# Moving two level-0 masks on VectorE to directly behind the product that they read

## The diff under test

On VectorE the two level-0 masks of a head now both stand between `matrix_A` and `full_output_1`. Before, the first chunk's stood behind `full_output_1` and the second chunk's behind `matrix_M`, `add` and the last-level mask. Because the two are now adjacent, one semaphore `s_n0` counts both, and `s_nP` counts only levels 1 to 6. The wait of `matrix_A` on the masks of the head before becomes one wait. To keep the number of semaphores, two signals at the end of the run (`s_tT`, `s_tB`) are merged.

```diff
--- before.py
+++ after.py
@@ -549,10 +549,10 @@
         s_b1 = sem("bias_only_in_psum")
         s_b1s = sem("bias_only_summed")
         s_facc = sem("expert_out_added")
-        s_tT = sem("gates_transposed")
+        s_tT = sem("gates_bias_transposed")
+        s_n0 = sem("neg_P_level0_ready")
         s_tc = sem("gates_copied")
         s_tj = sem("bias_only_joined")
-        s_tB = sem("bias_transposed")
         s_tcb = sem("bias_copied")
         s_to = sem("tail_in_psum")
         s_ffn = sem("ffn_complete")
@@ -653,7 +653,7 @@
 
             for back, level, other in P_bank_before[ch][k]:
                 if 0 <= x.j - back < NJ:
-                    ready(nc.tensor, s_nP[other], (x.j - back) * NLEV + level)
+                    ready(nc.tensor, s_nP[other], (x.j - back) * (NLEV - 1) + level - 1)
                     return
 
         def drive(step):
@@ -1049,7 +1049,7 @@
             def tail_bias(x):
 
                 if x.j == 2 * NE - 1:
-                    act.wait_ge(s_tB, 1)
+                    act.wait_ge(s_tT, 2)
                     a.copy(biasr, tail_b[:, 0:H]).then_inc(s_tcb, 1)
 
             def tail_silu(x):
@@ -1166,8 +1166,7 @@
                 spare(dve, s_Ah, x.j)
                 spare(dve, s_Al, x.j)
                 if x.j:
-                    dve.wait_ge(s_nP[0], (x.j - 1) * NLEV + 1)
-                    dve.wait_ge(s_nP[1], (x.j - 1) * NLEV + 1)
+                    dve.wait_ge(s_n0, 2 * x.j)
                 for w in range(2):
                     ins = v.tensor_tensor(four(A32)[:, w], sims[:, :, 0, :], four(Eb)[:, w], ALU.mult)
                 ins.then_inc(s_A, 1)
@@ -1201,7 +1200,8 @@
                         new = new.rearrange("p w (b s c) -> p w b s c", s=2, c=1 << k)[:, :, :, 0, :]
                     else:
                         new = new.rearrange("p w (b c) -> p w b c", c=HALF)
-                v.tensor_tensor(new, src, mk.unsqueeze(1).to_broadcast(wide), ALU.mult).then_inc(s_nP[ch], 1)
+                v.tensor_tensor(new, src, mk.unsqueeze(1).to_broadcast(wide), ALU.mult) \
+                    .then_inc(s_nP[ch] if k else s_n0, 1)
 
             def residual(x, ch):
 
@@ -1499,12 +1499,12 @@
                 at_lag(3, mask, 6, 0)
                 at_lag(6, branches)
                 at_lag(2, matrix_A)
+                at_lag(2, mask, 0, 0)
+                at_lag(2, mask, 0, 1)
                 at_lag(4, full_output_1)
-                at_lag(2, mask, 0, 0)
                 at_lag(2, matrix_M)
                 at_lag(5, add)
                 at_lag(3, mask, 6, 1)
-                at_lag(2, mask, 0, 1)
                 at_lag(1, own_gates)
                 at_lag(1, columns)
                 at_lag(1, bias_sum)
@@ -1682,7 +1682,7 @@
                     pe.wait_ge(s_tj, 1)
                     for h in range(KH):
                         last = nc.tensor.transpose(tail_b[:, h * P:(h + 1) * P], biasT[:, h, :], ident[:])
-                    last.then_inc(s_tB, 1)
+                    last.then_inc(s_tT, 1)
 
             def tail_out(x):
 
@@ -1750,8 +1750,10 @@
 
             def level_X(x, k, ch):
 
-                ready(pe, s_nP[ch], x.j * NLEV + k)
-                if k == 0:
+                if k:
+                    ready(pe, s_nP[ch], x.j * (NLEV - 1) + k - 1)
+                else:
+                    ready(pe, s_n0, 2 * x.j + ch)
                     spare(pe, s_X[ch], x.j * NLEV)
                     mm(b_X[:, ch].rearrange("p a w t -> p (a w t)"), id16[:, 0:P], id16[:],
                        start=True, stop=False, skip_group_check=True)
```

## What the kernel has to compute

```python
def step(state, inp):
    q_t, k_t, v_t, b_t, d_t = inp
    state = state * d_t[..., None, None]
    Sk = jnp.einsum('bhi,bhij->bhj', k_t, state)
    delta = (v_t - Sk) * b_t[..., None]
    state = state + jnp.einsum('bhi,bhj->bhij', k_t, delta)
    o = jnp.einsum('bhi,bhij->bhj', q_t, state)
    return (state, o)
state, o = jax.lax.scan(step, state0, (tm(q), tm(kk), tm(v), tm(beta), tm(decay)))
...
y = o * jax.nn.silu(zz)
y = y * jax.lax.rsqrt(jnp.mean(y * y, axis=-1, keepdims=True) + 1e-06) * norm_w
out = jnp.einsum('btv,ov->bto', y.reshape(B, T, VDIM), W_out)
```

## Baseline

| what | value |
|---|---|
| times of the kernel before | 425.49, 440.57 and 440.93 us (median 440.57) |
| the profiled execution's own time | 425.73 us |
| its span on the slowest core (core 1) | 423.8 us |
| spans of the eight cores | 418.0 to 423.8 us |
| granted TensorE clock, mean of a core | 0.944 to 0.965 |
| busy: TensorE, VectorE, ScalarE, GpSimd | 373.3, 351.2, 338.9, 309.5 us (88%, 83%, 80%, 73%) |
| chain that ended last | TensorE 60%, issue 13%, ScalarE 8%, VectorE 8%, DMA 7%, GpSimd 3% |

### Its profile

One profiled execution on the slowest core, in us unless ns is written; L12 is line 12 of the kernel. 1 busy time (PEld: TensorE's weight loads), 2 busy tenths in 40 slices (PEclk: granted clock), 3 DMA queues, 4 the chain that ended last, 5 costly groups with the idle time before them and its releaser, 6 DMA issues.

```text
span 423.8 us, 11956 instructions; the slowest of 8 cores (418.0 to 423.8 us)
## 1 busy us (share of the span) xinstructions
PE 373.3 (88%) x4170; PEld 320.2 (76%) x4170; DVE 351.2 (83%) x932; ACT 338.9 (80%) x867; POOL 309.5 (73%) x336
## 2 busy tenths in 40 slices
PE   2628789798999999999999999999999999897764
PEld 1426577587888888898888888888888788785652
DVE  3697788698999999998989898989899899876433
ACT  1895657588989898989898989898989998966451
POOL 3846896667999799988998998889888855424210
PEclk9956969699999999999999999999999999999885
DMA  8649998646397766958595858484849100000000
GB/s 186 224 106 215 274 234 216 168 136 146 56 200 163 174 165 162 178 136 178 142 196 133 181 149 189 128 185 140 198 134 204 27 2 4 2 0 2 2 0 26
DMA packets 16426, 56.79 MB, mean 134 GB/s; under 512 B 1864, under 2 KB 6256, under 8 KB 12400
## 3 DMA queue, kind: packets, MB, share of 16 engines
q1 hardware_dynamic: 10288, 40.82, 33.3%
q0 software_dynamic: 6080, 15.21, 22.5%
HBM read 70.93 MB, written 0.29 MB: 168 GB/s over the span
## 4 chain that ended last, share of the span: by engine, by line
PE 60%; issue 13%; ACT 8%; DVE 8%; DMA 7%; POOL 3%; SPq 1%; ACTq 0%; POOLq 0%; DVEq 0%
PE b_shared L1552 8%; PE b_shared L1590 6%; PE b_shared L1576 6%; PE b_X L1759 5%; DMA decay_rows<-decay_scratch 5%; PE b_shared L1848 4%; PE b_shared L1564 4%; PE b_shared L1811 3%; DVE conv L1125 3%; PE b_P L1747 2%; PE b_shared L1732 2%; DMA weights_raw<-in_wattn 2%; PE b_s L1793 2%; PE b_shared L1705 2%; PE b_s L1827 1%
## 5 line engine op out<-in xcount | busy, mean ns | idle before, releaser
L1125 DVE SCALAR_TENSOR_TENSOR conv<-b_shared,conv_w,conv 128x255 f32<-128x255 f32 (+2 forms) x192 | 82.9, 473 | 9.4 <-ACT conv L867 8.9
L75 POOL TENSOR_TENSOR expert_lo<-weights_raw,expert_hi 128x512 f16<-128x512 f32 x64 | 73.9, 1158 | 0.3
L918 ACT CAST X_XT<-b_X 128x256 f16<-128x256 f32 x160 | 60.3, 384 | 7.6 <-PE b_X L1759 6.8
L75 POOL TENSOR_TENSOR front_w_lo<-weights_raw,front_w_hi 128x512 f16<-128x512 f32 x48 | 60.1, 1270 | 7.3 <-ACT front_w_hi L81 7.0
L1204 DVE TENSOR_TENSOR neg_P<-b_P,level_masks 128x128 f16<-128x128 f32 x160 | 45.2, 283 | 16.3 <-PE b_P L1747 15.7
L1747 PE MATMUL b_P<-X_XT,A_hi 128*128 128x64 f16 x384 | 43.8, 196 | 4.2 <-ACT X_XT L918 2.5
L1759 PE MATMUL b_X<-neg_P,X_XT 128*128 128x64 f16 x320 | 39.1, 195 | 2.1 <-DVE neg_P L1204 1.7
L782 POOL TENSOR_TENSOR E_strict_beta<-E_incl_beta,identity_beta 128x512 f32<-128x512 f32 x16 | 20.3, 1267 | 26.6 <-DVE E_incl_beta L1159 26.6
L1759 PE MATMUL b_X<-X_XT,neg_P 128*128 128x64 f16 x320 | 38.9, 193 | 0.0
L1747 PEld LDWEIGHTS b_P<-X_XT,A_hi 128*128 128x128 f16 x384 | 30.4, 103 | 10.2 <-issue 4.0
L1590 PE MATMUL b_shared<-expert_hi,hidden_hi 128*128 128x256 f16 x128 | 34.9, 272 | 0.0
(11 more groups left out here) (280 smaller groups left out, 1409.7 us busy)
## 6 DMA issues: line engine op xcount, KB each, us to landing
weights_raw<-in_wexp SPq DMA_DIRECT2D x16, 1024.0 KB, 8.8
weights_raw<-in_wattn SPq DMA_DIRECT2D x15, 1024.0 KB, 7.0
expert_hi<-in_wexp POOLq DMA_DIRECT2D x15, 512.0 KB, 10.1
front_w_hi<-in_wattn POOLq DMA_DIRECT2D x14, 384.0 KB, 10.7
decay_rows<-decay_scratch SPq DMA_DIRECT2D x16, 256.0 KB, 11.3
x_other<-in_x SPq DMA_DIRECT2D x7, 256.0 KB, 11.6
out_w_hi<-in_wattn POOLq DMA_DIRECT2D x7, 256.0 KB, 12.5
weights_raw<-in_wattn SPq DMA_DIRECT2D x1, 768.0 KB, 8.8
```

The lines of the kernel that those rows point to most:

```text
L75: return g.tensor_tensor(lo, raw, hi, ALU.subtract)
L918: a.copy(grown(XX[x.q], ch, k), grown(b_X, ch, k)).then_inc(s_X[ch], 1)
L1125: ins = v.scalar_tensor_tensor(cv[:, m, old:], src, tap_weight(S, x.j, m, tap), cv[:, m, old:], ALU.mult, ALU.add)
```

## A guess before measuring

The prediction took TensorE as the bound, closely followed by VectorE. From 425.7 us it added 2 us for waiting transposes and subtracted 3 us for VectorE's saving, giving about 425 us, range 419 to 441 us.

## On the chip

New time over old: 1.0139, so slower.

The changed kernel took 432.01, 432.87 and 435.40 us, against 425.49 and 428.36 us of the kernel before: a ratio of 1.0139, 95% interval 1.0076 to 1.0202, so it is slower by about 6 us. A second comparison on another chip gave 1.0134 (1.0064 to 1.0205). The profiled execution took 432.87 us, and its cores' spans are 424.4 to 429.8 us where before they were 418.0 to 423.8.

The account below looks back on a forecast made before the run.

Parts of the forecast that it names:

- The first: TensorE's transposes, sharing the addition's bank, wait about 0.1 us per head: at most 16 x 0.13 = 2 us lost.
- The second: Of up to 12 us saved on VectorE, 2 to 3 us reach the end, where the chain runs over VectorE.
- Just behind A, near 275.5 us, the weight split of GpSimd before this one has ended, and the next waits until o_chunk has been written.: VectorE's second level-0 mask, moved behind A, avoids GpSimd's splits and takes 0.29 instead of 1.04 us per head.
- the lateness of the addition: On VectorE, the addition into attn_sum ends near 277.65 instead of 277.45 us, one mask later, about 0.2 us.
- The gain that did not come: VectorE saves 0.75 us per head, up to 12 us busy time over 16 heads; 2 to 3 us reach the end.
- The rival: o_chunk 0.4 us later delays GpSimd's y and splits; TensorE waits: 0.5 us per head, 434 us; no separate chance given.
- The contention: On VectorE, a mask reading only SBUF took 1.04 us during GpSimd's weight split, 0.29 us with GpSimd mostly idle.

## Review

### Why the prediction was wrong

The measured cost is about 6 us, where the prediction had a gain of less than 1 us. Its sum had two terms: at most 2 us lost, because TensorE's transposes would wait for a later addition, and 3 us gained, because VectorE would have less to do. The first was the right mechanism and came out somewhat larger, 2.4 us over heads 3 to 15. The second did not come. And 2.8 us were lost in the first two heads, for which the sum had no term.

- **The main cause.** Both masks now run ahead of M and of the addition into `attn_sum`, and these two give back PSUM banks that TensorE needs for its next products. VectorE's work behind A comes later, and TensorE, the engine that bounds the steady steps (busy for 99.5 of the 100 us from 200 us on, on core 3), waits. In heads 0 and 1 this costs 2.8 us (47.5 to 50.3 us from the similarities of head 0 to those of head 2). In the steps from head 3 to head 12 it costs 0.26 to 0.32 us each by the medians (22.07 to 22.33 us and 21.04 to 21.36 us), and from head 3 to head 15 2.4 us in all (means of 256.1 and 258.6 us). Another 1.0 us lies behind the similarities of head 15, and no run was made for that part. With only the order of the masks put back, and the new semaphores kept, the kernel took 1.0025 times the time before (0.9994 to 1.0056); with the changed order it takes 1.0134 to 1.0139 times.
- **The step that failed outright: "Just behind A, near 275.5 us, the weight split of GpSimd before this one has ended, and the next waits until o_chunk has been written."** (o_chunk is what `full_output_1` writes; GpSimd's `y` reads it, and the split stands behind `y`.) From head 2 on this holds nearly: both masks take 0.3 us, but the first one 0.4 us in heads 7, 9 and 11, where it still meets the end of a split. In the steps of heads 0 and 1 there is no o_chunk yet, and GpSimd goes on without a pause. The pair of head 1 took 3.56 us ahead of M, and TensorE stood 1.29 us for the bank that M gives back; in head 0 it stood 1.44 us. It could have been read before: in the kernel before, the one mask of head 1 that stood ahead of M had taken 1.76 us. With the old places in those two heads alone the distance from head 0 to head 2 was 47.1 us again and the kernel 430.7 us, where the one before took 428.6.
- **The step that was mis-sized: the lateness of the addition.** The prediction had the addition 0.2 us later, the pitch from one mask to the next instruction, and the transposes about 0.1 us later, at most 0.13. Counted from A, the medians are 0.41 us later for M, 0.28 us for the addition and 0.20 us for the transposes. Taking o_chunk from between A and the masks uncovered a wait: a mask reads A and starts 0.85 us after A's start, while o_chunk, which does not, had started after 0.66 us. The second mask adds the rest. Before, the transposes had started 0.13 us after the addition's end; now they start 0.06 us after it, so only 0.07 us of that was slack. With six products moved ahead of those transposes, so that TensorE had work while it waited, the step fell from 21.36 to 21.17 us, where the kernel before has 21.04. Where the last 0.1 us comes from is open.
- **A part of the loss in the first heads comes with the clock.** Between 50 and 100 us TensorE's granted clock had a mean of 0.87 over the cores before and of 0.84 after, at levels of 2.4 and 1.2 GHz; the core that lost most (52.4 us from head 0 to head 2) has 0.80. TensorE was busy for less of that stretch (41.9 of 50 us, was 43.5, means over the cores). Among cores with the same granted clock there, 0.86, the distance from head 0 to head 2 has a mean of 47.6 us with these two heads' masks in the old places (19 cores of four traces) and of 49.4 us with them in the new ones (9 cores of four traces). So about 1.8 us is there without a slower clock, and the rest comes with more cores at a lower one; that the idle time brings the lower clock about is likely, and not shown.
- **The gain that did not come.** The prediction had VectorE save up to 12 us of busy time, 2 to 3 of which would reach the end. In the steady heads the second mask did fall from 1.04 to 0.30 us. But over all heads the level-0 masks fell only from 22.0 to 14.9 us, since those of heads 0 and 1 got longer, and VectorE's busy time only from 352.0 to 349.5 us (means over the cores). GpSimd's products come up to 0.6 us later after A, and one of them now holds up a small VectorE instruction of the norms, which took 0.67 instead of 0.17 us in six heads. What follows the second mask's old place on VectorE, the first chunk's residual of the head before, waits for TensorE: VectorE's waits for residuals rose from 7.6 to 9.9 us. With both losses mended the kernel took 0.9984 times the time before (0.9939 to 1.0029), so no gain can be told from the noise.
- **The rival: GpSimd late, because o_chunk comes late, at 0.5 us per head.** GpSimd was late, by 0.60 us at its first product behind o_chunk and 0.5 us later on. But with the six products moved ahead of TensorE's transposes it was exactly as late, and 0.2 of the 0.3 us per step went. With o_chunk right behind A, as early as before, and both masks behind it, the kernel took 438.2 us, more than the changed kernel. The second mask met GpSimd's `y` there, took 0.85 us, and made the addition 0.64 us and the step 0.58 us later; so that run does not show what o_chunk alone is worth.
- **The contention was read rightly.** The masks read two tensors from SBUF and are long when a GpSimd instruction is under way as they start: over all traces 1283 of the 1284 level-0 masks that started with GpSimd idle took 0.3 us. The end of a long one stands 0.16 to 0.23 us behind the end of GpSimd's instruction (277.58 + 1.04 = 278.62 us against 278.42). This agrees with the Trainium skill, "SBUF — State Buffer", section "Who interferes with whom": a VectorE instruction with two SBUF inputs contends with a GpSimd instruction that reads SBUF, and the ports that they share are an exclusive lock. In head 1 one mask was held through two GpSimd instructions in a row, longer than the one that was under way as it started.

### What to carry to other kernels

An instruction that is moved ahead of others delays each of them; look for those that give a buffer back to the engine that bounds the kernel, and read how much slack they have (here 0.07 us). A saving on an engine that then waits is worth nothing, and a stall on the bounding engine counts nearly in full (2.7 us of it in the first two heads, where 2.8 were lost). What a neighbour engine waits for in the steady steps may not exist in the first ones: read the first steps apart.

### What was not expected of the hardware

A mask of 0.3 us took 1.83 us, longer than any single GpSimd instruction beside it. In head 1 of the changed kernel, core 3, the first of the pair starts at 76.40 us, while GpSimd issues a DMA (76.24 to 76.84), and ends at 78.23, 0.20 us behind the product that follows the issue (76.86 to 78.03). The second ends at 79.96, behind two more products that follow each other without a pause, the last of which ends at 79.79 us. So VectorE did not get in between GpSimd's instructions. Whether the DMA issue itself held the first mask was not tried; over all traces 93 of the 101 level-0 masks that started during a DMA issue on GpSimd were held like this, and 8 took 0.3 us.

The steps became 0.58 us longer for an addition 0.64 us later, and 0.32 us for 0.28, of which 0.2 us went when TensorE had other work to do: on an engine without slack, small delays of a buffer's return pass nearly one to one.
